# A later wait before two transposes, and the gamma product in another PSUM bank, in a gated cross-attention and ternary FFN kernel

**Trace summary.** The page is one execution under the profiler, slowest core; times in us unless marked ns, Lnnn a source line. Parts: engine busy times, 40 slices in busy tenths (PEclk is TensorE's granted clock), DMA queues, the critical chain, the costliest instruction groups (busy, mean ns, idle before and its releaser), DMA issues.

```text
span 793.9 us, 14966 instructions
## 1 busy us (share of the span) xinstructions
PE 764.0 (96%) x5610; PEld 438.4 (55%) x5610; DVE 646.9 (81%) x1132; ACT 472.8 (60%) x756; POOL 265.0 (33%) x256
## 2 busy tenths in 40 slices
PE   5888999999999999999999999999999999999995
PEld 4566777777777777544444444444444444444442
DVE  7697888789889888679779789699699698876865
ACT  2378886666666667466376466566555654764651
POOL 2342466756867676404004003021040040202000
PEclk9879999999999999999999999999999999999998
DMA  8158865555554444100102102102003002021011
GB/s 308 54 174 235 230 147 131 155 128 133 119 117 109 81 94 95 27 1 20 34 1 54 53 1 74 33 8 79 19 20 86 0 26 79 0 63 44 0 40 67
DMA packets 112496, 62.33 MB, mean 79 GB/s; under 512 B 97600, under 2 KB 98112, under 8 KB 112448
## 3 DMA queue, kind: packets, MB, share of 16 engines
q1 hardware_dynamic: 112448, 61.69, 29.2%
HBM read 29.69 MB, written 8.39 MB: 48 GB/s over the span
## 4 chain that ended last, share of the span: by engine, by line
issue 50%; POOL 7%; DVE 0%; POOLq 0%
POOL xs L1199 6%; DVE t L1385 0%; POOL grs L1208 0%; POOLq L1149 0%; POOLq L1199 0%; DVE t L1409 0%; POOL g_rs L1192 0%; POOL t L1187 0%; POOLq L1210 0%; POOLq L1197 0%; POOL t L1182 0%; DVE gr L1389 0%; POOLq L1207 0%; POOL t L1185 0%; POOLq L623 0%
## 5 line engine op out<-in xcount | busy, mean ns | idle before, releaser
L1235 PE MATMUL psum<-wt,gw 128*128 128x512 f16 x1024 | 236.7, 379 | 0.0
L1303 ACT ACTIVATE gf<-psum 128x512 f32<-128x512 f32 x128 | 75.6, 590 | 180.8 <-PE psum L1224 175.8
L1235 PEld LDWEIGHTS psum<-wt,gw 128*128 128x128 f16 x1024 | 99.5, 98 | 119.5 <-issue 0.8
L1347 DVE SCALAR_TENSOR_TENSOR gw<-gf,wsc,gw 128x512 f16<-128x512 f32 x128 | 103.1, 805 | 50.8 <-ACT gw L1309 50.7
L1224 PE MATMUL psum<-g_xt_odd,wt 128*128 128x512 f16 x512 | 117.7, 379 | 0.0
L1224 PE MATMUL psum<-g_xt,wt 128*128 128x512 f16 x496 | 114.2, 379 | 0.0
L1309 ACT ACTIVATE gw<-gf,wsc 128x512 f16<-128x512 f32 x128 | 92.4, 722 | 4.4
L813 PE MATMUL psum<-wo,ot 128*128 128x512 f16 x384 | 88.3, 379 | 0.0
L1208 POOL TENSOR_TENSOR grs<-ge,neg_half 128x4 f32<-128x4 f32 x8 | 8.1, 1017 | 238.4 <-DVE ge L1381 238.4
L1224 PEld LDWEIGHTS psum<-g_xt_odd,wt 128*128 128x128 f16 x512 | 50.1, 98 | 60.4
L1355 DVE TENSOR_TENSOR s<-s,gf 128x512 f32<-128x512 f32 x112 | 82.9, 740 | 0.0
(11 more groups left out here) (166 smaller groups left out, 1136.2 us busy)
## 6 DMA issues: line engine op xcount, KB each, us to landing
xs<-x SPq DMA_DIRECT2D x16, 512.0 KB, 4.2
wt<-w_ffn SPq DMA_DIRECT2D x8, 1024.0 KB, 5.4
wc<-w_ffn SPq DMA_DIRECT2D x16, 512.0 KB, 4.5
out<-ob SPq DMA_DIRECT2D x28, 256.0 KB, 2.1
wt<-wk_t SPq DMA_DIRECT2D x1, 1024.0 KB, 5.9
wt<-wq_t SPq DMA_DIRECT2D x1, 1024.0 KB, 8.1
wt<-wv_t SPq DMA_DIRECT2D x1, 1024.0 KB, 11.3
wt<-wo_t SPq DMA_DIRECT2D x1, 1024.0 KB, 13.3
```

Source lines behind the costliest of these rows:

```text
L1235: last = mm(R[tt][:, :], gw[:, a, h, tt * P:(tt + 1) * P], wpr[:, h, :], start=(h == 0 and a == 0), stop=(h == HB - 1 and a == 1))
L1303: a_.activation(gf[:, h % GR], Z[h % NZ][:, :], ACT.Gelu, scale=1.0 / X_SCALE).then_inc(gelu_done, 1)
L1347: v.scalar_tensor_tensor(gw[:, 1, h, :], gf[:, h % GR], wsc[:, h:h + 1], gw[:, 0, h, :], ALU.mult, ALU.subtract).then_inc(gw_ready, 1)
```

**Starting point.**

- time, median of 3 runs: 795.77 us (793.99 to 798.14)
- profiled execution, its own time: 795.77 us
- span of its profile: 793.9 us
- TensorE matmuls busy: 764.0 us, 96%
- VectorE busy: 646.9 us, 81%
- ScalarE busy: 472.8 us, 60%
- GpSimd busy: 265.0 us, 33%
- mean granted TensorE clock: 0.984 of full speed

**Task.**

```python
x = x + jnp.tanh(g_xattn[0]) * xattn(_layernorm(x), ctx_1024, w_q, w_k, w_v, w_o)
x = x + jnp.tanh(g_ffn[0]) * ffn(_layernorm(x), W_fc, ln_w, ln_b, W_proj)

def absmean(W):                          # used on W_fc and on W_proj
    gamma = jnp.mean(jnp.abs(W)) + EPS
    Ws = W / gamma
    return jnp.sign(Ws) * jnp.minimum(jnp.round(jnp.abs(Ws)), 1.0)

def ffn(x, W_fc, ln_w, ln_b, W_proj):
    h = jax.nn.gelu(x @ absmean(W_fc).T, approximate=False)
    return layernorm(h, ln_w, ln_b) @ absmean(W_proj).T
```

**Modification.** The wait of turn_x ahead of the transposes into g_xt asks for all 32 Q projections where it asked for 30. The gamma product is put into bank Q and not O. TensorE does it before it transposes the probabilities, after a wait for the Q bank to be free, and it waits for the thresholds before the Q projection and not after it.

```diff
--- before.py
+++ after.py
@@ -645,7 +645,7 @@
                                 sp.wait_ge(q_prod, 2 * i - 2)
                                 to = xts[i % 2][:, :, :, s * P:(s + 1) * P]
                             else:
-                                sp.wait_ge(q_prod, 2 * NP - 2)
+                                sp.wait_ge(q_prod, 2 * NP)
                                 to = g_xt[:, :, :, (2 * (i - NP) + s) * P:(2 * (i - NP) + s + 1) * P]
                             sp.dma_start_transpose(to.rearrange("p a k n -> p (a k) n"),
                                                    axh[:, s].rearrange("p a n -> p (a n)")).then_inc(ax_turned[s], 16)
@@ -829,7 +829,7 @@
 
                         def gamma_sums(w):
                             pe.wait_ge(asum_done, w + 1)
-                            mm(O[:, 0:1], ones[:], asum2[:, w:w + 1], start=True, stop=True).then_inc(g_prod, 1)
+                            mm(Q[:, 0:1], ones[:], asum2[:, w:w + 1], start=True, stop=True).then_inc(g_prod, 1)
 
                         def half(i, s, par, n=None, gamma=None):
 
@@ -839,15 +839,15 @@
                             if known:
                                 pe.wait_ge(shifted, n)
                                 scores(i, s, par, sc_ps)
+                            if gamma is not None:
+                                pe.wait_ge(q_ready, n + 2)
+                                gamma_sums(gamma)
                             if known >= 1:
                                 transpose_p(n - 1, 1 - s)
-                            if gamma is not None:
-                                pe.wait_ge(x_done, n - 3)
-                                gamma_sums(gamma)
                             pe.wait_ge(q_ready, n + 2)
-                            project_q(i + 1, s, 1 - par, Q, turned=(known >= 2))
                             if gamma is not None:
                                 pe.wait_ge(thr_made, gamma + 1)
+                            project_q(i + 1, s, 1 - par, Q, turned=(known >= 2))
                             if known == 3:
                                 pe.wait_ge(wo_lo, 1)
                             if known >= 3:
@@ -1028,7 +1028,7 @@
                         def thresholds(w):
 
                             dve.wait_ge(g_prod, w + 1)
-                            v.tensor_scalar(thr[:, 0, w:w + 1], O[:, 0:1], 1.0 / (HF * D), GAMMA_EPS, ALU.mult, ALU.add).then_inc(tseq, 1)
+                            v.tensor_scalar(thr[:, 0, w:w + 1], Q[:, 0:1], 1.0 / (HF * D), GAMMA_EPS, ALU.mult, ALU.add).then_inc(tseq, 1)
                             dve.wait_ge(tseq, 2 * w + 1)
                             v.tensor_scalar(thr[:, 1, w:w + 1], thr[:, 0, w:w + 1], -0.5, None, ALU.mult).then_inc(tseq, 1)
                             dve.wait_ge(tseq, 2 * w + 2)
```

**After the run.** Slower: a run takes 1.6% more time than it did.

| | before | after |
|---|---|---|
| median of 4 runs | 795.49 us (793.99 to 798.14) | 808.47 us (807.29 to 811.74) |
| ratio to before | | 1.0164, 95% interval 1.0139 to 1.0187 |
| span of the profile | 793.9 us | 805.4 us |
| TensorE matmuls busy | 764.0 us | 764.7 us |
| VectorE busy | 646.9 us | 646.5 us |

What follows compares the result with a forecast made beforehand. The prediction took TensorE to bound the attention stage. It added 3.4 us (gamma edit), 7.2 us (late output projection) and 0.5 us (clock less absorbed stalls), 11.1 us, to 795.8 us: 806.9 us, range 801.5 to 811 us.

Steps and rivals of the forecast that it cites:

- TensorE sets the pace, so what is added to its stream moves the end: Attention stage: nearly every TensorE instruction starts as the one before ends, so an added wait moves the end by its length.
- The gamma edit costs 1.7 us twice, 3.4 us: Two gamma halves: TensorE reaches the Q projection near 89.4 us, stands for the threshold until about 91.1 us; 3.4 us.
- The load would go 9.6 us late, the comparison start near 311.4 us: Sync queue: transpose held 9.6 us, last weight chunk's load behind it; comparison starts near 311.4 us instead of 301.75.
- The output projection starts 7.2 us late: End of attention: after the late comparison, the output projection of 312.18 us can start near 319.4 us, 7.2 us late.
- the path through ScalarE: End of attention: ScalarE's similarly held work, alternative to the low half's transpose, lets the output projection start near 319.4 us.
- A stand of 6 us may cost clock, 1 us: TensorE after its stand: a stretch may run at 0.50 clock, as after earlier gaps; 1 us put on that.
- Existing stalls absorb 0.5 us: Existing stalls absorb a little of the added waiting; 0.5 us taken off.
- The way to the other side: Last chunk's load off the chain, queue slack absorbs the transpose, score shift ends early: 796 us; within half a per cent 0.07.

**Why the prediction was right, and which of its terms were off.**

The prediction said 806.9 us (801.5 to 811), slower, by three terms: 3.4 us for the gamma edit, 7.2 us for the held sync queue, 0.5 us for the clock net of slack, 11.1 us in all. The measured time is 808.47 us against 795.49 us, 13.0 us more, ratio 1.0164 (1.0139 to 1.0187).

**The main cause is the load of the last weight chunk, which stands behind the held transpose in the in-order sync queue.** The new wait holds the transpose from about 299.6 us (its old place, 3.1 us later because the traced execution came into this half 3.1 us later) to 309.30 us, and the load goes at 310.59. GpSimd compares the chunk only then (from 314.48 us), and behind this comparison stand VectorE's normalization, which keeps TensorE idle for 6.37 us, and ScalarE's work, which empties the output bank at 323.09 us, 0.1 us before TensorE's output projection starts. With this wait alone the kernel took 805.44 us against 795.85. With the wait kept and the load put ahead of the transpose it took 795.56 us. With the transpose free and the load alone held it took 803.64 us. So the held transpose costs nothing of its own, and the held load nearly all (7.8 of 9.6 us; 1.3 us of the difference is the transpose's own place ahead of the load in the queue). Of the 13.2 us that the halves of the attention stage grew by in the trace, 8.4 lie in the half n = 30.

**The second cause is the wait for the thresholds ahead of the Q projection, 2.0 us in each of two halves.** With the gamma edit alone the kernel took 799.7 us against 795.85. Moving that one wait in the kernel before, with the product in its old place and bank, made the same two halves longer by 2.03 us each. The two causes add up: 9.6 us and 3.9 us alone, 13.0 us together.

Step by step:

- *TensorE sets the pace, so what is added to its stream moves the end.* Right. From n = 5 on the halves outside the touched ones kept their length within 0.03 us, apart from 0.19 and 0.57 us in two of them, which differ between the traced executions of the other kernels too, and the feed-forward part began 11.47 us later in a span that grew by 11.5 us.
- *The gamma edit costs 1.7 us twice, 3.4 us.* The mechanism was right, the term too small: the two halves grew by 2.03 and 2.02 us. TensorE was to reach the projection near 89.4 us and stand until about 91.1 us, and so it did: on the time scale of the kernel before (the changed one was 1.69 us ahead there) its transposes ended at 89.45 us, and it stood for 1.71 us. What failed is the step that took this stand for the cost. The projection had started at 89.15 us and now starts at 91.17 us, 2.02 us later. The other 0.3 us was lost ahead of the stand: with the product put before them, the transposes of the probabilities began 0.80 us after the half's last score products, not 0.53. With the product left in its old place the stand was 1.88 us and the half grew by the same 2.03 us.
- *The load would go 9.6 us late, the comparison start near 311.4 us.* Right. It started at 314.48 us in an execution that had come into this half 3.08 us later, so at 311.40 on the old scale.
- *The output projection starts 7.2 us late.* It is 8.0 us: from the half's score products to the projection it took 9.61 us against 1.64. The term was mis-sized after the comparison, which ended where it was forecast (near 314.2 us). The prediction's own links, 1.2 us for the low half and some 3 us for its transpose, lead from there to 318.4 us and not to its 319.4, so 1.0 us of the 7.2 had no link behind it; the path through ScalarE was named but not added up. It ran from the end of the low half to the projection in 4.8 us (318.45 to 323.23 us). GpSimd makes ScalarE's shift in four small operations, which before took 1.6 us from the first's start to the last's end (305.81 to 307.39 us) and now 2.4 us (318.53 to 320.96). The first alone took 1.08 us and not 0.23: it fell beside VectorE's ternarize, as in every run with the late load (1.07 or 1.08 us), while with the load put first the ternarize came later and it took 0.23. ScalarE's three operations behind the shift then took 2.1 us. The prediction named two possible last links, the transpose of the attention output and ScalarE's held work; it was the second. The projection's idle time ends with ScalarE's emptying of the bank, at 323.09 us.
- *A stand of 6 us may cost clock, 1 us.* Right that it does. The twelve matmuls of the output projection took 3.17 us against 2.75, so 0.4 us; with the new wait alone 3.77, so 1.0 us. With 26 extra matmuls that kept TensorE busy through the stand they took 2.75 us.
- *Existing stalls absorb 0.5 us.* Wrong: nothing was absorbed. With one edit alone, every half from n = 3 on outside the touched ones kept its length or grew by up to 0.13 us. That a stall within one half moves along with TensorE is my reading of this; no run tests it. The clock booked at 1.0 us and the slack at minus 0.5 came to 0.5 us where the changed kernel's trace has 0.4: that this part of the sum came out close is luck.

The way to the other side, that the last chunk's load is off the chain and the time stays at 796 us, did not come about. It does with the load issued ahead of the held transpose: the time is then 795.56 us.

**What to carry to other kernels.**

In this kernel a wait in an in-order issue queue was paid by what stood behind it, and the transfer that it guards was the one thing that did not mind. Before such a wait is made later, list what the queue issues next and how long each of those can be late. When a wait is moved ahead of a long operation on the bound engine, its price is the distance from the operation's old start to the moment that the awaited value is ready; here VectorE's earlier work set that moment, so making the input of the value earlier brought nothing.

**What the hardware showed beside this.**

**The clock after a stand, and what it costs, depends on what follows.** Stretches of the changed kernel: length, busy time by engine (PE, PEld, DVE, ACT, POOL), then the granted clock, DMA share and GB/s.

```profile
312.00:316.00 4.00, 2.19 (x49) 1.65 (x46) 0.00 (x0) 0.00 (x0) 1.52 (x1) 1.00 0.36 119
316.00:320.00 4.00, 0.00 (x0) 0.00 (x0) 2.60 (x3) 0.00 (x0) 3.76 (x5) 0.66 0.08 17
320.00:324.00 4.00, 3.14 (x12) 2.28 (x13) 3.24 (x5) 3.01 (x6) 3.55 (x5) 0.50 0.45 85
324.00:328.00 4.00, 4.00 (x60) 2.73 (x60) 1.98 (x5) 4.00 (x7) 3.17 (x3) 0.99 0.64 124
```

The granted clock fell from 2.4 to 1.2 GHz (1.00 to 0.50) while TensorE stood (in the kernel before it had been 0.50 between 36 and 40 us too, after gaps), and was back from 324 us on. With 26 extra matmuls put into the stand it stayed full, with the columns as above:

```profile
316.00:320.00 4.00, 4.00 (x20) 1.83 (x19) 0.95 (x1) 0.00 (x0) 3.83 (x2) 1.00 0.00 0
320.00:324.00 4.00, 2.89 (x18) 1.59 (x16) 3.97 (x6) 1.31 (x2) 3.68 (x7) 1.00 0.34 66
```

The price was not the slow instructions as such. The ten transposes took 2.37 us instead of 1.28 in all three kernels with an empty stand (the changed one, the new wait alone, and the load alone held), and that cost next to nothing, since ScalarE was the last link: with the transposes fast, the projection started 9.49 us after the half's score products, against 9.61. Only the projection behind them paid, and by an amount that differed between executions: 2.75 us at full clock, 3.17, 3.77 and 4.48 us after stands of 6.37, 6.31 and 4.60 us. What sets how much of the projection falls under the low clock was not tried. The Trainium skill, page "TensorE: Matmul & The Clock Gate", section "Loop structure matters more than you think", has the same picture: a long wait for a transfer between matmuls leaves TensorE on the low clock for those that follow. The trace agrees, with the numbers above.

**GpSimd and VectorE took turns.** In the changed kernel VectorE's ternarize (L1015), which reads two SBUF tiles, took 2.16 us from 317.36, against 1.28 us for the chunk before it, in this kernel as in the kernel before; it began beside GpSimd's subtraction, which kept its usual 1.16 us until 318.45. GpSimd's next operation, on 128x2 elements, then took 1.08 us instead of 0.23 and ended at 319.61, as the ternarize did at 319.52. That is what it looks like when one waits and then the other, nearly in full. It is not new: in the kernel before the same ternarize took 2.17 us from 307.41, and GpSimd's addition behind it 2.25 us instead of 1.27. What the late load changed is which GpSimd operation pays, here one on the chain. The Trainium skill, page "Trainium Architecture — The Big Picture", section "What this means for kernel authors", says that these two engines share a pair of SBUF ports by an exclusive lock and not by a split of its bandwidth. The trace fits that: two durations are longer by 0.88 and 0.85 us, and those around them are as ever.
